# The last residual of a four-layer kernel added on the rows, with x laid out by transfers through device memory

**Trace summary.** The page is one execution under the profiler, slowest core; times in us unless marked ns, Lnnn a source line. Parts: engine busy times, 40 slices in busy tenths (PEclk is TensorE's granted clock), DMA queues, the critical chain, the costliest instruction groups (busy, mean ns, idle before and its releaser), DMA issues. The chain is left out here.

```text
span 1954.1 us, 28232 instructions
## 1 busy us (share of the span) xinstructions
PE 1706.0 (87%) x7007; PEld 1019.5 (52%) x7007; DVE 1317.8 (67%) x5422; ACT 938.0 (48%) x2523; POOL 318.4 (16%) x732
## 2 busy tenths in 40 slices
PE   7999999937666888999569999999997958999997
PEld 3445666613222444222366777777765744555554
DVE  6777676688888798875768898880274593444443
ACT  3884676627333333333125666666665732333322
POOL 1222222200000000000012333333332010000000
PEclk9999898978778898999659999999998977999999
DMA  6000000000000000000100000000000000000000
GB/s 178 1 1 1 1 2 1 2 0 1 0 1 0 1 1 1 0 1 0 43 1 1 0 0 0 0 0 0 0 1 1 1 0 1 12 12 20 11 11 21
DMA packets 14558, 16.04 MB, mean 8 GB/s; under 512 B 1780, under 2 KB 11768, under 8 KB 13816
## 3 DMA queue, kind: packets, MB, share of 16 engines
q1 hardware_dynamic: 14456, 14.95, 2.8%
HBM read 10.75 MB, written 4.19 MB: 8 GB/s over the span
## 5 line engine op out<-in xcount | busy, mean ns | idle before, releaser
L1320 PE MATMUL psum<-wide,Wih 128*128 128x512 f32 (+1 forms) x504 | 325.7, 764 | 118.1 <-DVE win_o L1374 60.1
L1593 PEld LDWEIGHTS psum<-Whh,hT 128*128 128x128 f32 x2048 | 248.4, 192 | 61.7 <-issue 55.7
L1593 PE MATMUL psum<-Whh,hT 128*128 128x128 f32 x2048 | 249.3, 275 | 0.0
L1576 PE MATMUL psum<-wide,Wih 128*128 (+1 forms) x516 | 242.7, 593 | 1.0 <-PEq L1500 1.0
L1320 PEld LDWEIGHTS psum<-wide,Wih 128*128 128x128 f32 x504 | 105.3, 213 | 248.8 <-issue 103.3
L1624 ACT ACTIVATE scaled<-psum,weight 128x128 f32<-128x128 f32 x512 | 145.9, 369 | 125.5 <-PE psum L1593 125.5
L1645 POOL TENSOR_TENSOR total<-total,scaled 128x512 f32<-128x512 f32 x112 | 142.9, 1276 | 245.0 <-ACT scaled L1624 245.0
L232 PE MATMUL psum<-tab 128*128 128x512 f32 x320 | 175.7, 635 | 0.0
L1610 ACT ACTIVATE hT<-psum,b 128x512 f32<-128x512 f32 x258 | 167.6, 695 | 6.9 <-PE psum L1576 5.7
L1323 PE MATMUL psum<-win_o,Whh 128*128 128x512 f32 (+1 forms) x288 | 139.3, 566 | 0.0
L1772 PEld LDWEIGHTS psum<-lstm_state,lstm_V 128*128 128x128 f32 x768 | 99.4, 196 | 68.7 <-DVE lstm_state L1844 55.3
(11 more groups left out here) (545 smaller groups left out, 3058.0 us busy)
## 6 DMA issues: line engine op xcount, KB each, us to landing
out<-x SPq DMA_DIRECT2D x16, 256.0 KB, 3.4
tab<-in_tables SPq DMA_DIRECT2D x1, 1378.5 KB, 6.1
Wih<-in_Wih SPq DMA_DIRECT2D x1, 1024.0 KB, 5.5
Whh<-in_Whh SPq DMA_DIRECT2D x1, 1024.0 KB, 9.1
Wih<-in_W SPq DMA_DIRECT2D x1, 1024.0 KB, 6.1
Whh<-in_W SPq DMA_DIRECT2D x1, 1024.0 KB, 8.2
L_gnn_Wg<-in_L_gnn_Wg SPq DMA_DIRECT2D x2, 64.0 KB, 5.1
L_gnn_W<-in_L_gnn_W SPq DMA_DIRECT2D x2, 64.0 KB, 3.1
```

Source lines behind the costliest of these rows:

```text
L1320: mm = T.matmul(bank[4 * j + gate][:, 0:cols], wih[:, w], at(p, batches, count, i * 2 + j, s), start=True, stop=s == 0)
L1576: T.matmul(bank[2 * (n % 2) + c][:, :], prm["W1"][:, e * HIDDEN + c * N:e * HIDDEN + (c + 1) * N], xnT[:, bass.ds(g, 1), :].rearrange("p a ...
L1593: mm = T.matmul(bank[4 + e % 2][:, at], hT[e % 2][c][:, at], prm["W2"][:, w:w + DIM], start=c == 0, stop=c == 1)
```

**Old kernel.**

| | us |
|---|---|
| median of three executions | 1950.89 |
| their range | 1948.46 to 1956.57 |
| the profiled execution, its own time | 1955.95 |
| its span, first to last instruction | 1954.1 |
| busy: TensorE / VectorE / ScalarE / GpSimd | 1706.0 / 1317.8 / 938.0 / 318.4 |
| start of the first block (transposing) | 1577.4 |
| start of the second block (LSTM) | 1615.0 |

**Reference program.**

```python
def _L1_ffn_ref(x, U_i, V_i, b_i, U_f, V_f, b_f, U_c, V_c, b_c, U_o, V_o, b_o):
    ...
    def step(carry, xs):
        h, c = carry
        xi_t, xf_t, xg_t, xo_t = xs
        i_t = jax.nn.sigmoid(xi_t + h @ V_i)
        f_t = jax.nn.sigmoid(xf_t + h @ V_f)
        g_t = jnp.tanh(xg_t + h @ V_c)
        o_t = jax.nn.sigmoid(xo_t + h @ V_o)
        c_new = h * c + i_t * g_t
        h_new = o_t * jnp.tanh(c_new)
        return ((h_new, c_new), h_new)
...
x = x + _L1_gnn_ref(_layernorm(x, axis=-1), adj, ...)
x = x + _L1_ffn_ref(_layernorm(x, axis=-1), ...)
```

**Modification.** SyncE, in the first block, stores x as it is to device memory (`aside`), waits for that, and issues four loads that bring it back as RES, laid out as the transposed pairs of rows are. The first turn's part of RES has a semaphore of its own. Raw transposes, XR, their evictions and GpSimd's part are gone. TensorE transposes the states themselves, and VectorE adds the row of RES while it takes them out of PSUM. The scaled copies of the weights are made at the end of the first block and no longer at the start of the second.

```diff
--- before.py
+++ after.py
@@ -1645,7 +1645,7 @@
                     G.tensor_tensor(total[:], total[:], scaled[e % 2][:], ALU.add).then_inc(added, 1)
 
 
-def last_lstm(nc, ctx, psum, bank, X, scale, shift, prm, ident, ones, out):
+def last_lstm(nc, ctx, psum, bank, X, scale, shift, prm, ident, aside, out):
 
 
     V, S, T, G = nc.vector, nc.scalar, nc.tensor, nc.gpsimd
@@ -1655,15 +1655,25 @@
         sb = lambda n, shape: own.enter_context(nc.sbuf_tensor("lstm_" + n, shape, F32))
         AHEAD = GW // B
         XN = sb("XN", [N, N + AHEAD, B])
-        XR = sb("XR", [N, N, B])
+        RES = sb("RES", [N, N // 2, DIM])
+        U3, V3, b3 = sb("U3", [N, 3 * N]), sb("V3", [N, 3 * N]), sb("b3", [1, 3 * N])
+        x_stored, first_back, others_back = sem("stored"), sem("fback"), sem("oback")
+        FIRST = AHEAD
         with ExitStack() as inner:
             isb = lambda n, shape: inner.enter_context(nc.sbuf_tensor("lstm_" + n, shape, F32))
             xh = [isb(f"xh{j}", [N, GW]) for j in range(STREAMS)]
-            xraw = [isb(f"xraw{j}", [N, GW]) for j in range(STREAMS)]
-            raw_ready = sem("raw")
-            xh_ready, xt_ready, xn_kept, xr_kept = (sem(n) for n in ("xh", "xt", "xnk", "xrk"))
+            xh_ready, xt_ready, xn_kept = (sem(n) for n in ("xh", "xt", "xnk"))
             flip = lambda t, n: t[:, 0:N, bass.ds(n * GROUP, GROUP)].rearrange("d t b -> d b t")
             with nc.Block() as block:
+                @block.sync
+                def _(sp):
+                    sp.dma_start(aside, X[:]).then_inc(x_stored, 16)
+                    sp.wait_ge(x_stored, 16)
+                    back = aside.rearrange("(q s) b d -> s b q d", s=2)
+                    for q, done in ((slice(0, FIRST), first_back), (slice(FIRST, N // 2), others_back)):
+                        for s in range(2):
+                            sp.dma_start(RES[s * B:(s + 1) * B, q, :], back[s][:, q, :]).then_inc(done, 16)
+
                 @block.tensor
                 def _(pe):
                     pe.sem_inc(xt_ready, 1)
@@ -1671,23 +1681,10 @@
                         for j in range(STREAMS):
                             pe.wait_ge(xh_ready, i * STREAMS + j + 1)
                             pe.wait_ge(xn_kept, i * STREAMS + 1)
-                            pe.wait_ge(xr_kept, i * STREAMS + 1)
                             for b in range(GROUP):
                                 at = slice(b * N, (b + 1) * N)
-                                T.transpose(bank[j][:, at], xh[j][:, at], ident)
-                            pe.wait_ge(raw_ready, i * STREAMS + j + 1)
-                            for b in range(GROUP):
-                                at = slice(b * N, (b + 1) * N)
-                                mm = T.transpose(bank[STREAMS + j][:, at], xraw[j][:, at], ident)
+                                mm = T.transpose(bank[j][:, at], xh[j][:, at], ident)
                             mm.then_inc(xt_ready, 1)
-
-                @block.gpsimd
-                def _(g):
-                    with g.Fori(0, GROUPS // STREAMS) as i:
-                        for j in range(STREAMS):
-                            g.wait_ge(xt_ready, i * STREAMS + 1)
-                            G.tensor_copy(xraw[j][:], X[:, bass.ds((i * STREAMS + j) * GROUP, GROUP), :]
-                                          .rearrange("p b d -> p (b d)")).then_inc(raw_ready, 1)
 
                 @block.scalar
                 def _(a):
@@ -1700,9 +1697,9 @@
 
                 @block.vector
                 def _(v):
-                    v.sem_inc(xr_kept, 1)
                     with v.Fori(0, GROUPS // STREAMS) as i:
                         for j in range(STREAMS):
+                            v.wait_ge(xt_ready, i * STREAMS + 1)
                             for b in range(GROUP):
                                 n = (i * STREAMS + j) * GROUP + b
                                 op = V.tensor_scalar(xh[j][:, b * N:(b + 1) * N],
@@ -1710,10 +1707,12 @@
                                                 scale[:, bass.ds(n, 1)], shift[:, bass.ds(n, 1)],
                                                 ALU.mult, ALU.add)
                             op.then_inc(xh_ready, 1)
-                        for j in range(STREAMS):
-                            v.wait_ge(xt_ready, i * STREAMS + j + 2)
-                            V.tensor_copy(flip(XR, i * STREAMS + j), bank[STREAMS + j][:, :].rearrange("d (b t) -> d b t", t=N))\
-                                .then_inc(xr_kept, 1)
+                    for k, gate in enumerate("ico"):
+                        f = 2.0 if gate == "c" else 1.0
+                        w = slice(k * N, (k + 1) * N)
+                        V.tensor_scalar(U3[:, w], prm["U_" + gate], f, None, ALU.mult)
+                        V.tensor_scalar(V3[:, w], prm["V_" + gate], f, None, ALU.mult)
+                        V.tensor_scalar(b3[:, w], prm["b_" + gate], f, None, ALU.mult)
 
         STEPS = 2 * AHEAD
         PAIRS = STEPS // 2
@@ -1721,14 +1720,12 @@
         state = sb("state", [N, STEPS, B])
         sig = [sb(f"sig{j}", [N, 3, B]) for j in range(2)]
         t1, u, cell, tcell = (sb(n, [N, B]) for n in ("t1", "u", "cell", "tcell"))
-        total = [sb(f"total{j}", [N, 2 * B]) for j in range(2)]
-        U3, V3, b3 = sb("U3", [N, 3 * N]), sb("V3", [N, 3 * N]), sb("b3", [1, 3 * N])
         ones_row = sb("ones_row", [1, GW])
 
         gates, rows = [psum[:, 0:3, :], psum[:, 3:6, :]], bank[6:8]
-        (prep, z_ready, o_ready, sig_ready, sigo_ready, t1_ready, u_ready, c_ready, tc_ready, h_ready, sum_ready,
+        (prep, z_ready, o_ready, sig_ready, sigo_ready, t1_ready, u_ready, c_ready, tc_ready, h_ready,
          rows_ready, rows_kept, written) = (sem(n) for n in ("prep", "z", "zo", "sig", "sigo", "t1", "u", "c", "tc",
-                                                             "h", "sum", "rows", "rowsk", "out"))
+                                                             "h", "rows", "rowsk", "out"))
 
         def turns(eng, turn):
 
@@ -1755,8 +1752,9 @@
 
                 def to_rows(pair, k):
 
-                    pe.wait_ge(sum_ready, pair + 1)
-                    T.transpose(rows[k % 2][:, 0:N], total[k % 2][:], ident).then_inc(rows_ready, 1)
+                    T.transpose(rows[k % 2][:, 0:N], state[:, 2 * (k % PAIRS):2 * (k % PAIRS) + 2, :].rearrange("d a b -> d (a b)"),
+                                ident)\
+                        .then_inc(rows_ready, 1)
 
                 for k in range(3):
                     inputs(0, 0, k, 0)
@@ -1790,6 +1788,7 @@
 
                 turns(pe, turn)
                 pe.wait_ge(rows_kept, N // 2 - 2)
+                pe.wait_ge(h_ready, N + 1)
                 to_rows(N // 2 - 1, PAIRS - 1)
 
             @block.scalar
@@ -1808,12 +1807,6 @@
             @block.vector
             def _(v):
 
-                for k, gate in enumerate("ico"):
-                    f = 2.0 if gate == "c" else 1.0
-                    w = slice(k * N, (k + 1) * N)
-                    V.tensor_scalar(U3[:, w], prm["U_" + gate], f, None, ALU.mult)
-                    V.tensor_scalar(V3[:, w], prm["V_" + gate], f, None, ALU.mult)
-                    V.tensor_scalar(b3[:, w], prm["b_" + gate], f, None, ALU.mult)
                 V.memset(cell[:], 0.0)
                 V.memset(t1[:], 0.0).then_inc(t1_ready, 1)
                 V.memset(ones_row[:], 1.0)
@@ -1823,10 +1816,11 @@
                 def keep(pair, k):
 
                     v.wait_ge(rows_ready, pair + 1)
-                    V.tensor_copy(X[:, bass.ds(pair, 1), :].rearrange("p a d -> p (a d)"), rows[k % 2][:, 0:N])\
-                        .then_inc(rows_kept, 1)
+                    row = RES[:, bass.ds(pair, 1), :].rearrange("p a d -> p (a d)")
+                    V.tensor_tensor(row, rows[k % 2][:, 0:N], row, ALU.add).then_inc(rows_kept, 1)
 
                 def turn(i, first):
+                    v.wait_ge(first_back if first else others_back, 2 * 16)
                     for j in range(STEPS):
                         t = i * STEPS + j
                         s = sig[j % 2]
@@ -1838,7 +1832,7 @@
                         V.scalar_tensor_tensor(cell[:], u[:], 2.0, t1[:], ALU.mult, ALU.add).then_inc(c_ready, 1)
                         if j % 2 == 0 and not first:
 
-                            v.wait_ge(sum_ready, i * PAIRS + j // 2 + 1 - PAIRS)
+                            v.wait_ge(rows_ready, i * PAIRS + j // 2 + 1 - PAIRS)
                         v.wait_ge(sigo_ready, t + 1)
                         v.wait_ge(tc_ready, t + 1)
                         V.tensor_tensor(state[:, j, :], s[:, 2, :], tcell[:], ALU.mult).then_inc(h_ready, 1)
@@ -1850,27 +1844,13 @@
                 turns(v, turn)
                 keep(N // 2 - 1, PAIRS - 1)
 
-            @block.gpsimd
-            def _(g):
-                def turn(i, first):
-                    for k in range(PAIRS):
-                        n = i * PAIRS + k
```

(14 more changed lines are left out.)

**Forecast.** The prediction took VectorE to bound the block preparing x, and TensorE and the recurrence to pace the LSTM. Savings of 12.4 + 1 + 0.7 = 14 us gave 1937 us, range 1929 to 1947.

**Outcome.** Change in run time: -0.75%.

The kernel after takes 1941.14 us (median of nine, 1933.12 to 1956.14) beside 1955.8 us of the kernel before, run along with it (median of nine); the ratio is 0.9925, with a 95% interval of 0.9899 to 0.9951. So it is faster by 10 to 20 us. The profiled spans are 1939.4 and 1954.1 us, 14.7 us apart.

A forecast was written before the change was run, and what follows sets the result against it.

The forecast's parts named there:

- the weights' scaling: First block's tail: the nine multiplications of the weights move beside it, 1 us more saved.
- VectorE bounds the block: Block preparing x: VectorE's sixteen normalisations (4.77 us) and four evictions nearly fill each 9.67 us round.
- The size of the round: Block preparing x: 4.8 us normalising plus 1.1 us of last transposes, 5.9 us a round; 12.4 us saved.
- The transfers hide: First block: store of x 18 us, 19 to 20 with start and four issues, hidden under 25 us.
- The strongest way to the slower side: Store and 512-byte transfers at a third of the rate hold block and LSTM: 1965 us; slower had chance 0.07.
- The LSTM: 0.7 us for the end of the chain: LSTM's end: GpSimd's last sum of 0.46 us and its two hand-overs leave the chain, 0.7 us saved.
- the sum: Whole kernel: 12.4 us in the block, 1 for the weights, 0.7 in the LSTM, 14 us saved.

**Why the prediction was right.**

**The main cause.** The kernel went from 1955.8 to 1941.14 us, and became 14.7 us faster in the profiled spans, because the block that prepares x for the LSTM lost VectorE's evictions of the transposed raw x and, beside them, GpSimd's copies and TensorE's raw transposes. The stretch from its first normalisation to the LSTM's first matmul went from 40.02 to 25.06 us. Two smaller terms nearly cancel: the LSTM took 1.9 us less and the untouched layers ahead 2.15 us more. Taken away step by step it was 35.08 us without GpSimd's copies, 33.23 without the raw transposes too, and 25.06 without the evictions and with the weights' scaling moved. So, in this order, the copies were 4.9 us, the raw transposes 1.9, and evictions and scaling 8.2, of which the scaling is 1.3. With the evictions alone taken away the stretch was 33.91 us, 6.1 less.

**VectorE bounds the block: right.** The prediction took VectorE's normalising and evicting to be what sets a round of 9.67 us. With copies and raw transposes gone but the evictions left, VectorE was busy without a gap and a round took 7.58 us; with all gone, 5.61.

**The size of the round: mis-sized by 0.3 us, to the careful side.** The prediction took 4.8 us for sixteen normalisations and 1.1 us for the last transposes, 5.9 in all. It was 4.19 + 1.43: the normalisations 0.6 us shorter, the wait for the transposes 0.3 us longer. The 4.8 was read beside GpSimd's copies, which the change also removes, and they were what stretched it. The trace before shows it. The first line below is of the normalisations (L1708) from 1577.5 to 1579.75, with copies running, the second of those from 1580 to 1583, without; the third is of the copies of the whole block (min/median/max ns, first and last start):

```profile
L1708 DVE TENSOR_SCALAR lstm_xh<-x,scale,shift x5: 335/632/639, 1577.6 to 1579.7; 128x128 f32 x5
...
L1708 DVE TENSOR_SCALAR lstm_xh<-x,scale,shift x12: 332/334/337, 1579.7 to 1582.5; 128x128 f32 x12
...
L1689 POOL COPY lstm_xraw<-x x16: 609/612/615, 1577.4 to 1606.0; 128x512 f32 x16
```

After the change all 64 take 335 to 347 ns. A normalisation that meets a copy of 0.61 us takes some 0.3 us longer. The Trainium skill ("SBUF — State Buffer", Who interferes with whom) says that VectorE and GpSimd share a pair of ports, that a tensor_scalar in its two-port mode contends for it, and that whoever is second is blocked to the end of the other's instruction; the trace agrees in kind. The prediction priced GpSimd's copies at nothing; taken away alone they made the stretch 4.9 us shorter. The stretch was foreseen to lose 12.4 us in the block and 1 us for the weights' scaling, 13.4 in all, and lost 13.7 and 1.3, 15.0 in all.

**The transfers hide: right, but two of their terms were off and nearly made up for each other.** The store of x and the loads that bring it back were to fit under the block. The store was put at 18 us and took 11.8; the start and the issue of four loads were put at 1 to 2 us and the issue alone took 9.67, of which the last load's was 7.54. SyncE was through 21.5 us after the block began, where 19 to 20 were foreseen, 2.2 us before the block's end. The first turn's part was to land under the LSTM's first matmuls and landed 7 us before the block ended. With no transfers at all the stretch was 25.04 us, as with them. With the store made twice it was 33.92: the block's end waits for SyncE, and the margin is thin. The strongest way to the slower side, transfers at a third of the rate of a load of 1,378.5 KB in 6.1 us (231 GB/s), did not come: the loads ran at 180 GB/s, the store at 356, and all landed before they were wanted. That case was put at 60 us up to the LSTM's start in place of 40, and at 1965 us in all; 20 us more, less the 0.7 us saved in the LSTM, would be about 1970.

**The LSTM: 0.7 us for the end of the chain, right.** From the last state to VectorE's last piece, with GpSimd's last sum gone, it went from 1.34 to 0.71 us. With the LSTM's part of the change alone the time was 1956.93 us beside 1956.96, and 96 steps took 238.09 us beside 238.05. From its first matmul to VectorE's last piece the LSTM took 1.9 us less in all; most of the rest goes with 2 us less at TensorE's lower clock.

**What the sum left out: TensorE's clock.** In the LSTM the clock rose 16.5 us after the first matmul and not 25.5 us after, but two more dips of 3.4 us came later, and so it nearly cancelled. In two of the experiments it did not: with the store made twice the LSTM took 325.90 us and with only GpSimd's copies gone 324.59, with 24.7 and 20.8 us at the lower clock, where it took 331.27 with 35.7 before. The scatter goes with the clock too: of nine executions the shortest, 1933.12 us, had a mean granted clock of 0.920, the longest, 1956.14 us, 0.906.

**The total: in part luck.** The 14 us of the forecast and the 14.7 measured agree because three terms that it did not have nearly cancel: 1.6 us more saved up to the LSTM's first matmul, 1.2 us more saved in the LSTM, and 2.15 us given back in the layers ahead. The forecast of 1937 us was 14 us below the 1950.89 of three executions. Nine executions of the kernel before had a median of 1955.8, 5 us more, and the 1941.14 us after are 4 us above the forecast for that reason. Executions of one kernel lie up to 23 us apart, so an agreement to a microsecond could not be foreseen.

**What to carry to other kernels.**

An engine's duration read beside a neighbour that the change also removes is not the duration after: look for two lengths of the same instruction in one trace (here 632 and 334 ns) and ask what ran beside the longer. A store of 4 MB and its reload through device memory replaced transposes at no cost under a block of 25 us. But count the time of the issuing engine beside the bytes, since the block's end waits for it: here the issue of the last of four loads took 7.54 us. When a stage is changed, measure the stage and not only the total: a stretch can lose 5 us and the time 11, or gain 9 and the time 3 to 4, as the clock falls elsewhere.

**What the hardware showed that was not expected.**

- Issuing four loads of 8,192 pieces of 512 bytes in all kept SyncE's queue for 9.2 to 9.7 us; issuing the store of the same 4 MB in long rows took 0.33. It is not a price by the piece: of two loads of 3,584 pieces each, one behind the other, the first took 0.63 us to issue and the second 7.54. What held the second was not found.
- The same evictions of 128x512 from PSUM took VectorE 1.27 us (median) with raw transposes and copies around them and 1.01 without, and ScalarE's took 1.30 and 1.05. Removing GpSimd's copies brought VectorE's mean from 1.21 to 1.14 only; what the rest is due to was not taken apart.
- The dips of the clock in the LSTM stand at the same places in kernels of the same form: 172, 250 and 270 us after its first matmul before, without the evictions, and without raw transposes and copies; 32, 54, 132, 152 and 288 us after it in the kernel after and in that kernel without transfers. But with the LSTM's part alone the one at 270 was missing, and without transfers one at 310 was added. With the store made twice and nothing else altered they stood at 72 and 150. Each dip lengthened the steps that it met by 1.3 to 1.6 us in all; eight steps without one took 19.1 to 19.4. What sets their places was not found.
